# Windowed cascaded attention and MLP: order of a turn's first scores, and the first projection input in parts

## What was changed

A turn's first scores (turns 1 to 11) are issued behind the next turn's first key product and the transposes of the same step. The first pair's projection input is loaded in three parts: heads 0 and 1, and head 2, before the last head's store, and head 3 alone behind it; GpSimd splits the first k-tile as soon as it is there (new semaphores `s_pin0`, `g_pj`), and then the second.

```diff
@@ -348,7 +348,7 @@
         s_set, g_set, s_setv = sem("memsets_done"), sem("k_blocks_zeroed"), sem("vector_consts_done")
         s_xa = [sem(f"x_loaded{g}") for g in range(GROUPS)]
         s_xr, s_eye0 = sem("residual_loaded"), sem("eye_zeroed")
-        s_pin = sem("proj_input_loaded")
+        s_pin, s_pin0 = sem("proj_input_loaded"), sem("first_heads_loaded")
         s_qst, s_kst, s_out = sem("q_stacked"), sem("k_blocked"), sem("out_stored")
         s_rf = [sem(f"relu_stored{t}") for t in range(TURNS - GROUPS)]
         s_rl = [sem(f"last_relu_stored{p}") for p in range(NPAIRS)]
@@ -362,6 +362,7 @@
         a_g, a_sq1, a_sq2 = sem("gelu_done"), sem("norm1_squares"), sem("norm2_squares")
         v_s, v_rs, v_n, v_f = sem("scores_read"), sem("sums_inverted"), sem("attended_scaled"), sem("feat_ready")
         v_conv, v_qs, v_ks = sem("conv_steps"), sem("q_split"), sem("k_stacked")
+        g_pj = sem("first_heads_split")
         v_pj, v_y = sem("proj_input_split"), sem("y_ready")
         v_l1, v_l2 = sem("norm1_steps"), sem("norm2_steps")
         g_conv, g_hl = sem("conv_pool_steps"), sem("h_lo_done")
@@ -452,6 +453,16 @@
                 for p, h, a, b, o in TILES[j]:
                     sp.dma_start(x[:, :, o:o + b - a], relu_d[p, :, :, h, a:b]).then_inc(s_pin, 16)
 
+            def load_first(last):
+
+                assert TILES[0] == [(0, h, 0, N, h * N) for h in range(2)]
+                x = kt3(proj_in, tokens(0)).bitcast(F32)
+                if last:
+                    sp.dma_start(x[D:P, 1, :], relu_d[0, D:P, 1, :, :].rearrange("d h n -> d (h n)")).then_inc(s_pin, 16)
+                else:
+                    sp.dma_start(x[:, 0, :], relu_d[0, :, 0, :, :].rearrange("d h n -> d (h n)")).then_inc(s_pin0, 16)
+                    sp.dma_start(x[0:D, 1, :], relu_d[0, 0:D, 1, :, :].rearrange("d h n -> d (h n)")).then_inc(s_pin, 16)
+
             def store_last(p):
                 t, j = ALL_TURNS[TURNS - GROUPS + p // GROUP], p % GROUP
                 await_(a_r, t.pairs0 + j + 1)
@@ -510,11 +521,12 @@
             for t in ALL_TURNS:
                 if t.t == TURNS - 1:
 
-                    store_last(0)
                     for i in range(HEADS - 1):
                         await_(s_rf[GROUPS * i], 32)
+                    load_first(False)
+                    store_last(0)
                     await_(s_rl[0], 32)
-                    load_proj(0)
+                    load_first(True)
                     store_last(1)
                 block_k(t)
                 stack_q(t)
@@ -654,6 +666,8 @@
             def proj(p, *parts):
                 T = tokens(p)
                 pe.wait_ge(v_pj, p * 2 + 2)
+                if p == 0:
+                    pe.wait_ge(g_pj, 2)
                 if p == 1:
 
                     pe.wait_ge(a_r, TURNS * GROUP)
@@ -752,14 +766,19 @@
             q_product(ALL_TURNS[0])
             for s in range(FIRST_STEP, LAST_STEP):
                 t, k = front_of(s)
-                if 0 <= s + SCORES_LEAD < UNITS:
-                    scores(s + SCORES_LEAD)
+
+                unit = s + SCORES_LEAD
+                first = unit % UPT == 0 and unit > 0
+                if 0 <= unit < UNITS and not first:
+                    scores(unit)
                 if t and k in K_AT:
                     k_product(t, K_AT.index(k))
                 if t and k in V_AT:
                     v_product(t, V_AT.index(k))
                 if 0 <= s - TRANSPOSE_LAG < UNITS:
                     transposes(s - TRANSPOSE_LAG)
+                if 0 <= unit < UNITS and first:
+                    scores(unit)
                 if 0 <= s - ATTEND_LAG < UNITS:
                     attend(s - ATTEND_LAG)
                 if ended(s - TURN_LAG):
@@ -1227,11 +1246,13 @@
                 pool.tensor_tensor(lo, src, hi.bitcast(F32), ALU.subtract).then_inc(g_split, 1)
 
             def first_proj_split():
-                x, hi = (a[:, 0:KT * tokens(0)] for a in (proj_in, proj_hi))
-                pool.wait_ge(s_pin, 16 * pieces_to(0))
-                pool.tensor_scalar(hi, x.bitcast(F32), 1.0, 0.0, ALU.mult, ALU.add).then_inc(v_pj, 1)
-                pool.wait_ge(v_pj, 1)
-                pool.tensor_tensor(x, x.bitcast(F32), hi.bitcast(F32), ALU.subtract).then_inc(v_pj, 1)
+
+                for kk, loaded, value, done in ((0, s_pin0, 16, g_pj), (1, s_pin, 16 * pieces_to(0), v_pj)):
+                    x, hi = (kt3(a, tokens(0))[:, kk, :] for a in (proj_in, proj_hi))
+                    pool.wait_ge(loaded, value)
+                    pool.tensor_scalar(hi, x.bitcast(F32), 1.0, 0.0, ALU.mult, ALU.add).then_inc(done, 1)
+                    pool.wait_ge(done, 1)
+                    pool.tensor_tensor(x, x.bitcast(F32), hi.bitcast(F32), ALU.subtract).then_inc(done, 1)
 
             def rsqrt(p, which):
                 steps, done, p0 = *((v_l1, g_p1) if which == 1 else (v_l2, g_p2)), powers_before(p, which)
```

## The computation

```python
for i in range(NH):
    if i > 0:
        feat = feat + chunks[i]
    qkv = _conv1x1(feat, Wqkv[i], bqkv[i])
    q, k, v = jnp.split(qkv, [KEY_DIM, 2 * KEY_DIM], axis=1)
    q = depthwise5x5(q, Wdw[i]) + bdw[i]
    attn = softmax(einsum('bcn,bcm->bnm', q, k) * SCALE + bias[i])
    feat = einsum('bdm,bnm->bdn', v, attn)
    feats.append(feat)
src2 = _conv1x1(relu(concatenate(feats)), Wproj, bproj)
x = _layernorm_cf(src + src2, norm1_w, norm1_b)
h = _conv1x1(gelu(_conv1x1(x, Wfc1, bfc1)), Wfc2, bfc2)
out = _layernorm_cf(x + h, norm2_w, norm2_b)
```

## The kernel as it stood

| | |
|---|---|
| median of 3 runs | 529.98 us (528.94 to 532.44) |
| the profiled execution | 530.91 us, span of its slowest core 529.1 us |
| spans of cores 0 to 7 | 527.4, 524.7, 524.6, 529.1, 527.8, 523.1, 522.8, 524.2 us |
| busy on the slowest core (3) | PE 480.7 us (91%), DVE 317.9 (60%), ACT 299.4 (57%), POOL 290.1 (55%) |
| the chain that ended last | PE 72%, DVE 16%, issue 4%, ACT 3%, DMA 3% |

### Its profile

One profiled execution on the slowest core, in us unless ns is written; L12 is line 12 of the kernel. 1 busy time (PEld: TensorE's weight loads), 2 busy tenths in 40 slices (PEclk: granted clock), 3 DMA queues, 4 the chain that ended last, 5 costly groups with the idle time before them and its releaser, 6 DMA issues.

```text
span 529.1 us, 8979 instructions; the slowest of 8 cores (522.8 to 529.1 us)
## 1 busy us (share of the span) xinstructions
PE 480.7 (91%) x2872; PEld 415.9 (79%) x2872; DVE 317.9 (60%) x857; ACT 299.4 (57%) x627; POOL 290.1 (55%) x356
## 2 busy tenths in 40 slices
PE   4488989888889799999999999999999999999993
PEld 3377878777778778998888888888888888888891
DVE  7879999999999455174246436453744474243433
ACT  3478888889999465544534353435442543534540
POOL 5878888887555203553465455546454644464450
PEclk9779999999999799999999999999999999999997
DMA  8533444544323323011002100210110020001010
GB/s 189 173 110 81 122 122 124 124 122 104 90 56 88 85 58 98 2 39 40 1 2 69 40 0 1 78 40 0 40 40 22 2 61 1 0 1 40 2 40 22
DMA packets 33420, 30.85 MB, mean 58 GB/s; under 512 B 5499, under 2 KB 27643, under 8 KB 33373
## 3 DMA queue, kind: packets, MB, share of 16 engines
q1 hardware_dynamic: 33373, 30.27, 21.7%
HBM read 16.15 MB, written 6.89 MB: 44 GB/s over the span
## 4 chain that ended last, share of the span: by engine, by line
PE 72%; DVE 16%; issue 4%; ACT 3%; DMA 3%; POOL 1%; SPq 1%; DVEq 0%; POOLq 0%; ACTq 0%
PE bank L735 26%; PE bank L748 26%; DVE conv L981 6%; PE bank L674 4%; PE bank L643 4%; DVE nscore L1023 3%; PE bank L575 3%; PE bank L613 2%; PE bank L626 2%; PE bank L706 2%; ACT prob L852 1%; DVE room L1008 1%; PE bank L711 1%; DVE x_in L1047 1%; PE bank L600 1%
## 5 line engine op out<-in xcount | busy, mean ns | idle before, releaser
L1268 POOL TENSOR_TENSOR room<-x_in,h_hi 128x504 fp32r<-128x504 f32 (+2 forms) x112 | 140.0, 1250 | 157.0 <-ACT x_in L906 81.9
L903 ACT ACTIVATE h_hi<-bank,vecs 128x504 fp32r<-128x504 f32 (+2 forms) x112 | 72.0, 643 | 170.8 <-PE bank L735 170.8
L748 PE MATMUL bank<-h_hi,w2h 128*128 128x504 f32 (+2 forms) x224 | 82.9, 370 | 0.1
L748 PE MATMUL bank<-room,w2h 128*128 128x504 f32 (+2 forms) x224 | 82.9, 370 | 0.0
L748 PE MATMUL bank<-h_hi,w2l 128*128 128x504 f32 (+2 forms) x224 | 82.8, 370 | 0.0
L906 ACT ACTIVATE x_in<-bank,vecs 128x504 f32<-128x504 f32 (+2 forms) x112 | 71.1, 635 | 0.0
L643 PE MATMUL bank<-vt,probt 98*98 98x98 f32 x576 | 63.8, 255 | 0.0
L852 ACT ACTIVATE prob<-nscore,nmax 98x196 f32<-98x196 f32 x144 | 57.8, 452 | 4.0 <-DVE nmax L1023 3.0
L735 PE MATMUL bank<-room,w1h 128*128 128x504 f32 x192 | 59.9, 393 | 0.0
L643 PEld LDWEIGHTS bank<-vt,probt 98*98 98x98 f32 x576 | 57.6, 172 | 0.0
L613 PE MATMUL bank<-room 128*98 128x392 f32 x72 | 31.9, 443 | 25.7 <-DVE nmax L1023 19.6
(11 more groups left out here) (133 smaller groups left out, 899.8 us busy)
## 6 DMA issues: line engine op xcount, KB each, us to landing
x_in<-in_xa SPq DMA_DIRECT2D x12, 294.0 KB, 4.4
room<-room SPq DMA_DIRECT2D x24, 147.0 KB, 2.6
room<-room SPq DMA_DIRECT2D x36, 98.0 KB, 2.0
relu_d<-relu SPq DMA_DIRECT2D x18, 147.0 KB, 3.0
proj_in<-relu_d SPq DMA_DIRECT2D x9, 168.0 KB, 2.8
y<-in_xr SPq DMA_DIRECT2D x9, 168.0 KB, 2.9
out<-r SPq DMA_DIRECT2D x9, 168.0 KB, 2.4
y<-in_xr SPq DMA_DIRECT2D x6, 196.0 KB, 3.1
```

The source lines that it names most:

```text
L748: mm = pe.matmul(acc[c][:, 0:T], w[:, f, c * P:(c + 1) * P], x[:, (p * FB + f) % HRING, 0:T], start=f == 0 and n == 0, stop=f == FB - 1 an ...
L903: act.activation(h_hi[:, b % HRING, 0:T], hid[f % 2][:, 0:T], ACT.Gelu, bias=col("b1", f)).then_inc(a_g, 1)
L1268: pool.tensor_tensor(h_lo[:, b % HRING, 0:T], h_f[b % 3][:, 0:T], h_hi[:, b % HRING, 0:T].bitcast(F32), ALU.subtract).then_inc(g_hl, 1)
```

## Measured

Faster: a run takes 0.66% less time than it did.

| | before | after |
|---|---|---|
| median | 530.43 us (6 runs) | 526.08 us (6 runs, 525.17 to 527.11) |
| the profiled execution, its span | 530.91 us, 529.1 us | 525.17 us, 523.4 us |
| spans of cores 0 to 7, us | 527.4, 524.7, 524.6, 529.1, 527.8, 523.1, 522.8, 524.2 | 522.7, 522.9, 522.1, 523.4, 523.0, 521.9, 522.2, 522.3 |

The ratio is 0.9934, 95% interval 0.9910 to 0.9959; it goes by fast runs alone, while the median of before counts one execution in a slower state (572.02 us). Predicted: 525.7 us. The fastest core barely moved (522.8 to 521.9 us); the spread of the eight shrank from 6.3 to 1.5 us.

What follows compares the result with a forecast made beforehand. TensorE bounds attention behind 199.9 us (319 us busy of 329), so only that stage's start can move. Core 3 gains some 4.5 us, core 4 3 to 4, the slowest core about 4.3: 525.7 us, range 522.8 to 529.2.

Steps and rivals of the forecast that it cites:

- the slowest core is decided by two different waits, on different cores: Before attention: core 3 (529.1 us) waits 2.44 us at the first projection; core 4 (527.8 us) loses 11.9 us to stacked-query waits.
- Core 3 gains some 4.5 us: First projection on core 3, the slowest at 529.1 us: removing TensorE's wait and the low clock gains about 4.5 us.
- 2.44 us of wait: TensorE's stand before core 3's first projection product, to be covered by a shorter split and an earlier load.
- 2.5 us of low clock: Core 3's projections and the attention between them: at full clock instead of 0.62 they take some 2.5 us less.
- Core 4 gets back a third of its 8.6 us of late-query waits, 3 us: Before first scores on core 4: key product and transposes fill the waits; ScalarE's exponentials and nearly full VectorE limit it.
- load and split would be in time: First projection: about 1.3 us less split behind the last head's store, load some 1.5 us sooner, covering the 2.44 us.
- the scores might come a microsecond late in every turn and cost time, up to 532 us: Strongest opposing case: with timely queries, moved scores come about 1 us later in 11 turns and VectorE waits; 532 us.

## Afterwards

### Why the prediction was right, and which of its terms was off

The prediction was 525.7 us, a gain of 4.3; measured were 526.08 us against 530.43 before, and 527.00 against 529.24 us when both were run again on another chip. By the ratios the gain is 0.66% (3.5 us) and 0.46% (2.4 us), so it is in part luck that the number came within 0.4 us. The main cause is the order: in the traces TensorE takes its products in program order, and in the old order a late query held up the next turn's key product, which did not need it and for which ScalarE, and behind it VectorE, had to wait (2.76 and 0.99 us in the turn of 16.24 us). With the moved scores alone the kernel took 0.32% less (0.19 to 0.44%), with the projection's input loaded and split in parts alone 0.09% less (0.22% less to 0.03% more).

- *That the slowest core is decided by two different waits, on different cores.* It held. In the profile of before core 3 (529.1 us) lost time at the projection and core 4 (527.8 us) at late queries; with only the projection's wait removed, a core that met late queries (nine turns of 130.4 us) still spans 527.7 us.
- *Core 3 gains some 4.5 us: 2.44 us of wait and 2.5 us of low clock (these add up to 4.9).* From the last turn's q product to the first projection product it took 17.65 us before and 14.97 us after, 2.7 us less; from there to the first MLP product 22.0 and 20.1 us, 1.9 us less, with the granted clock at 1.00 instead of 0.62. Together 4.6 us. The clock gave back what was forecast: the two halves of the projection and the attention between them took 6.26 us before and 4.34 after, of which 0.65 us are a new wait, for the last turn's query, that was not forecast. Another 1.6 us came before that, from an earlier start of its turns; that is luck, since in the profile of before the third turn's q product starts anywhere from 30.9 to 33.4 us, latest on core 3. The Trainium skill says in "TensorE: Matmul & The Clock Gate" (Part 1: The HAM clock gate) that the clock is set by how busy the engine has been recently, between 1.2 and 2.4 GHz; the trace agrees in what it shows: the half clock (0.50 for 2 us on core 4) came behind a wait of 1.81 us.
- *Core 4 gets back a third of its 8.6 us of late-query waits, 3 us.* This is the term that was mis-sized. The waits from the third turn on fell to 1.1 us within the turns up to the last q product, and these nine turns from 130.8 to 127.1 us: 3.75 us, 44%. The third was a guess at how much VectorE's full schedule would absorb. The rule that the turns show is another one: the first 1.0 us of each wait is free, what is above is paid in full, and the longest wait, 1.81 us, cost 2.2 us because the clock fell. By it the six waits cost 2.8 us (0.3 us for 1.31, 0.6 us for 1.64 and so on), and the fall of the clock some 1.4 us more. So only 4.2 of the 8.6 us could be won, and nearly all of it was: with the key product ahead of them the scores may start 0.63 us later before a turn grows (4.25 us behind the q product instead of 3.62), and five of the six late queries came no more than 0.02 us behind that.
- *That load and split would be in time.* They were: the split ended 0.84 us before TensorE came. The split's own length, not the load, set that end: both halves ran back to back on GpSimd. But only on core 3 was the wait worth its length. On the other seven cores TensorE waited 0.5 to 0.9 us there; without that wait it stands for the last turn's query instead, and with the projection's input in parts alone the way from the last q product to the first MLP product stayed at 35.3 us on average (35.4 before). Core 3 needed 39.7 us for it: its split started 5.45 us behind the issue of the load, 3.6 to 4.0 us on the others, and its clock fell behind the wait.
- *That the scores might come a microsecond late in every turn and cost time, up to 532 us.* This did not happen: turns without a wait take 14.07 us with the scores moved, 14.08 before. VectorE reads the first scores only behind its taps (in a turn on core 4 of the changed kernel 1.1 us after they end, and busy until then), so the microsecond was free.

What the prediction left out is chance. Which core meets a late query or a late load, and whether the clock falls behind it, changes from profile to profile: without the change the slowest core is the unlucky one of eight, and the change cuts that tail. Over the 72 turns of a profile the waits for the query went from 23 of 26.7 us to 4 of 3.2 us, while a core without late queries runs its turns in 14.1 us in either kernel. The Trainium skill's "DMA: Bandwidth & Descriptors" (Rules for kernel authors) advises to issue a DMA early and to wait on its semaphore late. The runs agree: the wait moved 0.97 us later within the engine's order, at the same issue, and two loads of no use between the transfers that stack the query, which make it late, cost the kernel 5.0 us in the old order (531.01 to 536.05) and 1.8 us in the new one (529.41 with the scores moved alone, 531.18 with the projection's part too); on the four cores with the shorter spans on that chip 4.8 and 2.6 us.

With the scores moved alone the wait before the projection went on six cores and shrank on two, because the load was issued 8.4 us behind the last q product instead of 9.2 to 9.5; why that came sooner is open, and so is why the query lands late on some cores and not on others.

### What to carry to other kernels

On an engine that works in program order, put the instruction that waits for a transfer behind ready work that other engines need, even if the transfer is mostly in time (here the key product was the work that counted); the gain is read from the slowest core's late turns, not from the mean. Before pricing a wait, set its length against the time of the stage it stands in, case by case: what the next engine's queue covers is free, the rest counts in full. With several cores, look at each core's own loss, since removing one core's wait only hands the time to the next, and look behind the wait on the same core too: here the next wait took up what the first gave back.

### What the runs showed that was not expected

- A wait before the scores sometimes halves TensorE's clock and sometimes not. With the query made late by two loads of no use, in the old order, waits of 2.17 and 2.19 us gave turns of 16.9 and 15.2 us: in the first the granted clock fell to 0.50, in the second it stayed at 1.00. With the query made late in the new order it fell to 0.50 behind a wait of 1.27 us.
- The eight cores of one execution differ by 6.3 us of span in the same program (522.8 to 529.1 us), and other cores have the longest spans in the next execution: core 0 spans 523.4 to 527.9 us in executions of the kernel before on one chip.
- On one chip, with the scores moved alone, core 3 had a granted clock of 0.97 in the MLP where core 4 had 1.00, which made that stage 3.4 us longer (316.8 against 313.4 us from the first to the last product of its first layer) and masks part of a gain made ahead of it.
